# First-stage constants sent in pieces, and rows copied ahead of statistics and the addition of x on VectorE

### Which function is being tuned?

```python
def reference(x, ...):                      # x: [2, 256, 96, 96] float32
    # layer norm over channels, then a deformable 3x3 convolution, batch norm, relu
    x = x + _deform_conv_bn_relu(_ln_c(x), w_off, b_off, w_dcn, b_dcn, gamma, beta)
    t = _to_tokens(x)                       # [2, 9216, 256]: 18,432 tokens
    t = t + _moe(_ln_t(t), router_w, w1, b1, w2, b2)
    return _from_tokens(t, x)

def _deform_conv_bn_relu(x, ...):
    om = _conv3x3(x, w_off, b_off)          # 27 maps: 18 offsets, 9 masks
    sampled = _bilinear_gather(x, py, px) * sigmoid(om[:, 18:27])
    out = einsum('bckhw,ock->bohw', sampled, w_dcn) + b_dcn
    return relu(batch_norm(out) * gamma + beta)

def _moe(tokens, ...):                      # 8 experts, the two best of each token
    combine = top-2 of softmax(tokens @ router_w.T), made to sum to 1
    out = tokens
    for e in range(8):
        out = out + combine[:, e:e + 1] * (gelu(tokens @ w1[e] + b1[e]) @ w2[e] + b2[e])
    return out
```

### What was edited?

SyncE sends the identity, two groups of x, the offset weights and the fold matrix first. The other 14 constants go two at a time behind the stores of groups 1 to 7, the frame's zeros behind groups 8 and 9, the 13 pieces of spare zeros behind groups 10 and later; the loop over groups is unrolled. Each engine waits for the constants that it needs next. In the routed stage `add_x` moves behind `copy_rows` and `places_of` in quarter 0, and `statistics` does so in quarter 2 once rows are being copied.

```diff
-        CONSTS = 19
+        CONSTS = 14
...
+                sp.dma_start(ident[:], ident_in).then_inc(ident_loaded, 16)
                 load(0, 0)
                 load(1, 1)
-                for dst, src in ((ident[:], ident_in), (fold[:], fold_in), (gy[:], grid_y), (gx[:], grid_x),
...
-                sp.wait_ge(zeroed, 1)
+                sp.wait_ge(woff_zeroed, 1)
                 for h in range(HALVES):
                     sp.dma_start(woff[:, h, :, :, 0:OFFS].rearrange("p a b j -> p (a b) j"),
-                                 w_off[:, h]).then_inc(consts_in, 16)
-                sp.dma_start(boff[0:OFFS, :], b_off).then_inc(consts_in, 16)
-
-                for b in range(B):
+                                 w_off[:, h]).then_inc(woff_loaded, 16)
+                sp.dma_start(boff[0:OFFS, :], b_off).then_inc(woff_loaded, 16)
+                sp.dma_start(fold[:], fold_in).then_inc(woff_loaded, 16)
+
+                def load_consts(i):
+
+                    for dst, src in ((before[:], before_in), (gy[:], grid_y), (gx[:], grid_x), (iota[:], iota_in),
+                                     (rowat[:], first_in), (sums[:], sums_in), (block_end[:], block_end_in),
+                                     (token_at[:], token_in), (row_at[:], row_in), (rws[:], router), (bdcn[:], b_dcn),
+                                     (gam[:], gamma), (bet[:], beta), (wdcn[:], w_dcn))[2 * i:2 * i + 2]:
+                        sp.dma_start(dst, src).then_inc(consts_in, 16)
+
+                def zero_frame(b):
...
-                for n in range(0, spare.shape[0], P):
+                def zero_spare(i):
+                    n = i * P
...
-                with sp.Fori(0, GROUPS // 2 - 1) as q:
-                    for s in range(2):
-                        store_patches(2 * q + s, s)
-                        sp.wait_ge(x_transposed, 2 * q + s + 1)
-                        load(2 * q + s + 2, s)
-                for s in range(2):
-                    store_patches(GROUPS - 2 + s, s)
+                for i in range(GROUPS):
+                    store_patches(i, i % 2)
+                    if i + 2 < GROUPS:
+                        sp.wait_ge(x_transposed, i + 1)
+                        load(i + 2, i % 2)
+                    if i == 0:
+                        sp.wait_ge(zeroed, 1)
+                    if 1 <= i <= CONSTS // 2:
+                        load_consts(i - 1)
+                    if i in (8, 9):
+                        zero_frame(i - 8)
+                    if 10 <= i < 10 + -(-spare.shape[0] // P):
+                        zero_spare(i - 10)
...
+                    if i == IMG_GROUPS:
+                        dve.wait_ge(consts_in, 16 * CONSTS)
+                        nc.vector.tensor_copy(before16[:], before[:])
...
-                        if q == 0 and entering:
-                            add_x(s)
                         if q == 0 and placing:
                             read_ranks(s - 2)
...
-                        if q == 2 and entering:
+                        if q == 2 and entering and n + 2 < 0:
                             statistics(s)
...
                         if 0 <= n + 2 < HALF_BLOCKS:
                             copy_rows(n + 2)
                             places_of(n + 2)
+                        if q == 2 and entering and n + 2 >= 0:
+                            statistics(s)
+                        if q == 0 and entering:
+                            add_x(s)
...
-                pe.wait_ge(consts_in, 16 * CONSTS)
+                pe.wait_ge(ident_loaded, 16)
```

More of the change, by code:

```diff
@@ L275, in build_metaformer @@
         f_ps = [banks[:, 2 * s:2 * s + 2, :] for s in range(2)]
+        ident_loaded = sem("ident_loaded")
+        woff_zeroed = sem("woff_zeroed")
+        woff_loaded = sem("woff_loaded")
         consts_in = sem("consts_in")
@@ L555, in _ @@
             def _(act):
-                act.wait_ge(consts_in, 16 * CONSTS)
                 def pad(i):
@@ L593, in masks @@
                     nc.scalar.activation(mask[:, tiles], om[:, tiles, 2 * TAPS:], ACT.Sigmoid).then_inc(masks_done, 1)
+                deviation(0)
                 act.wait_ge(zeroed, 1)
-                deviation(0)
                 for i in range(ZLAG):
@@ L599, in _ @@
                     pad(i)
+                act.wait_ge(woff_loaded, 16 * (HALVES + 2))
                 for i in range(ZLAG, GROUPS - 1):
@@ L639, in conv_result @@
                     last.then_inc(cres_done, 1)
+                act.wait_ge(consts_in, 16 * CONSTS)
                 act.wait_ge(places_done, 1)
@@ L739, in _ @@
             def _(dve):
-                nc.vector.memset(zeros[:], 0.0)
                 for n, value in enumerate((LN_C_EPS, LN_T_EPS, BN_EPS)):
                     nc.vector.memset(eps[:, n:n + 1], value)
-                nc.vector.memset(woff[:], 0.0)
                 nc.vector.memset(boff[:], 0.0)
+                nc.vector.memset(woff[:], 0.0).then_inc(woff_zeroed, 1)
+                nc.vector.memset(zeros[:], 0.0)
                 for h in range(HALVES):
@@ L752, in _ @@
                 nc.vector.memset(ones16[:], 1.0)
-                dve.wait_ge(consts_in, 16 * CONSTS)
-                nc.vector.tensor_copy(before16[:], before[:])
                 LN1 = 3
@@ L1220, in _ @@
                 for i in range(2 * ZLAG):
+                    if i == ZLAG:
+                        pe.wait_ge(woff_loaded, 16 * (HALVES + 2))
                     image_step(i, i % 2)
@@ L1227, in _ @@
                 offset_sum(GROUPS - 1)
+                pe.wait_ge(consts_in, 16 * CONSTS)
                 def transpose_samples(t):
```

### Where does the old version spend its time?

The page is one execution under the profiler, slowest core; times in us unless marked ns, Lnnn a source line. Parts: engine busy times, 40 slices in busy tenths (PEclk is TensorE's granted clock), DMA queues, the critical chain, the costliest instruction groups (busy, mean ns, idle before and its releaser), DMA issues.

```text
span 3177.2 us, 50725 instructions
## 1 busy us (share of the span) xinstructions
PE 2776.4 (87%) x14480; PEld 2142.8 (67%) x14480; DVE 2616.1 (82%) x8220; ACT 1639.0 (52%) x3241; POOL 1828.8 (58%) x1908
## 2 busy tenths in 40 slices
PE   1999878899999999999999999974999999999955
PEld 1666556666666766666766676653788888887844
DVE  2667579999999999999999999987788888875655
ACT  0344355555555555555655555555555555542234
POOL 0000067776677777777777777734677777775400
PEclk9999989999999999999999999986999999999976
DMA  5666489999999999999999999974677777777689
GB/s 160 176 178 174 129 344 409 386 409 410 407 403 407 402 403 400 408 404 401 405 402 401 406 405 403 403 278 158 215 241 245 242 236 238 242 230 223 213 354 371
DMA packets 355854, 1010.24 MB, mean 318 GB/s; under 512 B 57004, under 2 KB 79276, under 8 KB 355468
## 3 DMA queue, kind: packets, MB, share of 16 engines
q0 software_dynamic: 215808, 759.59, 60.7%
q1 hardware_dynamic: 139788, 247.66, 25.5%
HBM read 859.65 MB, written 147.42 MB: 317 GB/s over the span
## 4 chain that ended last, share of the span: by engine, by line
DMA 32%; PE 24%; DVE 18%; issue 9%; POOL 9%; ACT 5%; SPq 2%; POOLq 0%; ACTq 0%; DVEq 0%
DMA patch<-patch_table,index 27%; DVE banks L868 9%; PE banks L1195 6%; PE banks L1314 6%; PE banks L1326 5%; DVE blend L868 5%; POOL patch L522 4%; POOL results L540 4%; DMA out_y<-res 3%; ACT banks L622 2%; PE banks L1285 2%; PE banks L1303 1%; POOL patch_table L532 1%; ACT zsh L577 1%; PE banks L1278 1%
## 5 line engine op out<-in xcount | busy, mean ns | idle before, releaser
L522 POOL DMA_INDIRECT patch<-patch_table,index x1296 | 1226.2, 946 | 881.1 <-DVE bnmv L880 405.3
L1249 PE MATMUL banks<-samp,wdcn 128*128 128x256 f32 x5184 | 1227.9, 380 | 0.0
L868 DVE SCALAR_TENSOR_TENSOR banks<-patch,weight,banks 128x256 f32<-128x256 f32 x2592 | 1114.6, 482 | 82.7 <-ACT banks L622 44.2
L1249 PEld LDWEIGHTS banks<-samp,wdcn 128*128 128x128 f32 x5184 | 936.0, 191 | 100.8
L622 ACT ACTIVATE banks<-patch,weight 128x256 f32<-128x256 f32 x1296 | 618.5, 478 | 677.9 <-DMA patch<-patch_table,index 491.5
L1236 PE MATMUL banks<-ident,blend 128*128 128x128 f32 x2592 | 479.7, 294 | 133.2 <-DVE blend L868 102.7
L868 DVE SCALAR_TENSOR_TENSOR blend<-patch,weight,banks 128x256 f32<-128x256 f32 x1296 | 560.3, 473 | 0.0
L1236 PEld LDWEIGHTS banks<-ident,blend 128*128 128x128 f32 x2592 | 262.9, 141 | 440.1 <-issue 335.8
L540 POOL DMA_INDIRECT results<-yrow,dest_i x320 | 325.6, 1018 | 158.7 <-issue 85.0
L629 ACT ACTIVATE samp<-banks 128x512 f32<-128x512 f32 x648 | 375.3, 579 | 39.9 <-PE banks L1249 39.5
L532 POOL DMA_INDIRECT patch_table<-tok,to_row x288 | 276.8, 961 | 158.8 <-issue 84.4
(11 more groups left out here) (162 smaller groups left out, 2365.9 us busy)
## 6 DMA issues: line engine op xcount, KB each, us to landing
xrow<-patch_table SPq DMA_DIRECT2D x160, 258.0 KB
ygot<-results SPq DMA_DIRECT2D x72, 512.0 KB, 7.1
w2b<-in_experts SPq DMA_DIRECT2D x80, 384.0 KB, 3.7
patch_table<-xn SPq DMA_DIRECT2D x48, 576.0 KB, 3.4
patch<-patch_table,index POOLq DMA_INDIRECT x1296, 9.0
w1s<-in_experts SPq DMA_DIRECT2D x80, 256.0 KB
xin<-in_x SPq DMA_DIRECT2D x48, 384.0 KB, 3.9
xx<-in_x SPq DMA_DIRECT2D x36, 512.0 KB, 5.9
```

Source lines behind the costliest of these rows:

```text
L522: pool.indirect_dma_start(patch[:, n % SLOTS, :], None, table[0:ENTRIES], bass.IndirectOffsetOnAxis(ap=index[:, tile, k:k + 1], axis=0),). ...
L868: ins = nc.vector.scalar_tensor_tensor(blend[:, t % 2, j] if c == CORNERS - 1 else acc, patch[:, n % SLOTS, c * C:(c + 1) * C], weight[:, ...
L1249: last = nc.tensor.matmul(cv_ps[g % 2][:, m], wdcn[:, h, k, m * P:(m + 1) * P], samp[:, t % 2, h], start=(k == 0 and h == 0 and m == 0), s ...
```

### How fast was the old version?

| what | us |
|---|---|
| median of 3 runs (lowest, highest) | 3175.26 (3174.59, 3181.05) |
| the profiled execution, its own time | 3179.03 |
| span of the profile | 3177.2 |
| TensorE's first instruction starts | 18.62 |
| TensorE busy, 0 to 80 us | 12.22 |
| TensorE busy, 200 to 300 us (first stage) | 94.31 |
| TensorE busy, 2500 to 2600 us (routed stage) | 95.37 |
| VectorE busy, 2500 to 2600 us | 81.79 |
| ScalarE busy, 2500 to 2600 us | 58.31 |

### What did the forecast say?

The prediction took TensorE's order of work as the bound in both places. About 45 us gained at the start less 6 us charged is about 39 us; 3175.3 - 39 + 5 (routed stage) = 3141 us, 8 times in 10 between 3122 and 3155 us.

### What happened to the run time?

Change in run time: -0.64%.

The changed kernel takes 3156.57 us (median of 4 runs, 3155.21 to 3157.91), the kernel before 3176.25 us (median of 4, 3174.59 to 3181.05): the ratio is 0.9936, 95% interval 0.9918 to 0.9953, so 19.7 us faster. The forecast was 3141 us, with a range of 3122 to 3155 us.

The account below looks back on a forecast made before the run.

Parts of the forecast that it names:

- The start: First stage: with the identity first, the load of x group 2 lands near 21 instead of 66.10 us, about 45 us earlier.
- The charge for the pieces: First stage: wide convolution weights and frame columns sent between groups delay a few loads of x; 6 us charged.
- The routed stage: Steps of 20.9 us with TensorE as the chain: each of some 28 loses about 0.2 us, 5 us in all.
- two closed gaps: TensorE, each routed step: 0.53 us before a first layer and 0.49 us before the token transposes should both close.
- the delayed gelu: Routed stage, ScalarE: gelu follows the later statistics by 4.31 us, so the second layer begins 0.69 us later.
- The strongest way to a slower kernel: Routed stage: delayed statistics and addition come out in full on TensorE, 84 us over 28 steps, 3220 us; slower 0.02.

### Why was the prediction wrong?

**The main cause.** The change gains because TensorE starts early: the third group of x is transposed at 17.98 instead of 66.10 us. It gains 19.7 us rather than twice that because four column writes of the table's frame, moved from that idle start to between the groups, block SyncE's queue there. With each column of 97 rows sent as 96 rows and 1 row the kernel took 3134.7 us instead of 3156.57 us, and the gather of patches, which ends the first stage, started at 359.0 instead of 381.5 us.

**The start: right.** About 45 us were forecast for the early identity and x; it was 48.1 us.

**The charge for the pieces: the step that failed.** The prediction said that most of the moved bytes fit beside the group work and charged 6 us, without a working, for the loads that the convolution weights and the frame columns delay; the first stage gave back 24.0 us. The bytes of the columns are few, their rate is what counts. A column is 97 x 2 KB, 0.2 MB; at the measured 26 GB/s that makes 7.6 us by estimate, and four of them, one after another, some 30 us. Those writes run at a DMA share of 0.07, about one engine of 16, and everything behind them on SyncE's queue waits: the next store's issue took 8.77 us instead of 0.36 us, and the load of x came after it. The Trainium skill's page DMA: Bandwidth & Descriptors (Why a DMA increments its semaphore by 16 and not by 1) says why one engine: a transfer uses the largest number of engines up to 16 that divides the slowest dimension of both its sides, here 97 rows on either. The traces agree: 97 rows gave 0.07 and 26 GB/s, and with 96 rows and 1 row no such stretch was left (0.72 and 238 GB/s in the stretch from 76 to 80 us). The convolution weights, which the same charge named, cost little: sent in nine small pieces, with the columns as they were, they let the gather start 1.1 us earlier, and the kernel took 3152.0 us.

The evidence lay in the profile of before: from 28 to 44 us, 16 of TensorE's 38.12 us of idle time, the DMA share is 0.07 to 0.15 at 25 to 49 GB/s. The prediction read the whole idle time as queue order, which is removed by another order. This part of it was slow transfers, which the new order only moved.

**The routed stage: near in size, the mechanism right in part.** Forecast were two closed gaps (0.53 and 0.49 us), a second layer that waits for the delayed gelu instead, and 0.2 us lost a step. Both gaps closed, TensorE waits 1.63 us a step for the gelu, and a step went from 20.90 to 21.17 us: 0.27 us. The stretch with these steps is 8.3 us longer where 5 us were forecast. What the forecast took for granted, that TensorE alone sets the step of the kernel before, is not shown: GpSimd was as full there, as the next part says. The strongest way to a slower kernel, statistics and addition coming out in full on TensorE (3.0 us a step), did not come: the place of the addition does not lengthen the step, as with the addition put back alone a step took 21.24 us.

**What the forecast did not have.** GpSimd is full in these steps. In the kernel before, its 16 calls (16.02 us) and the pauses of 0.305 us between them (4.88 us) are the whole step of 20.90 us. With the statistics alone put back ahead of the row copy, TensorE's wait for gelu went, but a step took 20.89 us and not the 20.4 us that TensorE's remaining gap would leave, and VectorE waited 58.3 us in 23 waits for GpSimd's scatter. That does not change the result's sign, but a better order on VectorE did not bring a step below that of the kernel before. The stretch before those steps, 4.9 us shorter, was not forecast either, and its cause is open.

The terms together: 24.3 us from the first stage, 0.4 us up to the first statistics, 4.9 us from the steps before the rows, 8.3 us lost in the steps with rows and 2.5 us gained behind them make the 23.8 us between the two profiled executions; the medians differ by 19.7 us. So the charge was 18.0 us short, and the 4.9 and 2.5 us, which the forecast did not have, brought the total nearer to it by luck.

### What carries over to other kernels?

An idle time that ends with a late load has two possible parts, the order of the queue and the rate of what stands in it. Read the DMA share inside the idle time before promising that a new order removes it: here a share near one sixteenth was transfers on one engine, which ran at 25 or 26 GB/s in either place. Mend their shape first (here 96 + 1 rows instead of 97). When work is moved behind another on one engine, follow every consumer of the moved work; here the late statistics held the gelu in ScalarE's list, and TensorE paid with one wait of 1.63 us for the two gaps of 1.02 us that were closed.

### What did the runs show of the hardware that was not expected?

A GpSimd call of an indirect DMA that starts during the addition of x on VectorE, a tensor-tensor operation with both inputs in SBUF, is stretched as if it began only when that addition is nearly over. Timelines of the changed kernel, VectorE and then GpSimd:

```profile
2554.27 1.23 DVE L942 TENSOR_TENSOR base<-base,xx 128x1024 f32<-128x1024 f32 x1
```
```profile
2553.17 0.96 POOL L554 DMA_INDIRECT results<-yrow,dest_i  x1 [0.30 <-issue]
2554.43 1.89 POOL L554 DMA_INDIRECT results<-yrow,dest_i  x1 [0.30 <-issue]
```

The call that starts 0.16 us into the addition takes 1.89 instead of 0.96 us. In the kernel before, where the call came about 0.44 us into it, it took 1.61 us, and with the addition put back ahead of the row copy a call that came 0.94 us into it took 1.11 us. In all three the call ends 2.05 us after the addition began. The Trainium skill's page SBUF — State Buffer (SBUF: two separate sides) states that a VectorE instruction with two SBUF inputs and a GpSimd instruction that reads SBUF exclude each other for the whole instruction, the one that starts first going first. The trace agrees for a call that starts during the addition, with 0.93 us. For a call that starts first it does not show the rule: in the kernel before a call begins 0.83 us ahead of the addition in most steps, and with the addition put back ahead of the row copy some begin 0.33 us ahead of it, and the profile shows the two side by side, the call at its usual 0.96 us and the addition at its usual 1.22 us. In the changed kernel GpSimd shows hardly a wait for another engine in these steps, yet freeing it did not shorten the step: with the addition placed where such calls lost next to nothing, GpSimd had some 1.0 us of slack in a step, and the step stayed at 21.24 us. An engine that looks full because its calls are stretched by another need not be the only one that sets the pace; only moving the stretch showed it.
